# A four-layer graph network on one core: in layer 0 the first mixing takes unsplit float32 operands, two products change PSUM banks, and the steps stand in another order

**Profile.** One profiled execution on the slowest core, in us unless ns is written; L12 is line 12 of the kernel. 1 busy time (PEld: TensorE's weight loads), 2 busy tenths in 40 slices (PEclk: granted clock), 3 DMA queues, 4 the chain that ended last, 5 costly groups with the idle time before them and its releaser, 6 DMA issues.

```text
span 2570.6 us, 46797 instructions
## 1 busy us (share of the span) xinstructions
PE 2532.8 (99%) x13346; PEld 2151.5 (84%) x13346; DVE 1593.0 (62%) x3886; ACT 1453.9 (57%) x2714; POOL 1555.0 (60%) x2471
## 2 busy tenths in 40 slices
PE   7999999999999999999999999999999999999999
PEld 6778888888888888888888888888888887888887
DVE  7777777777777543333333335667676777677776
ACT  5455555555555554444444446666666666676665
POOL 7577666677666652222222225777777678887777
PEclk9999999999999999999999999999999999999999
DMA  4111111111111321111111112222212223434443
GB/s 136 54 58 45 40 47 39 43 44 40 43 39 45 105 80 58 45 59 43 61 43 61 43 65 80 84 79 97 97 65 98 93 86 108 151 129 147 150 144 121
DMA packets 146771, 196.91 MB, mean 77 GB/s; under 512 B 55571, under 2 KB 56595, under 8 KB 146710
## 3 DMA queue, kind: packets, MB, share of 16 engines
q1 hardware_dynamic: 138560, 183.55, 21.5%
q10 hardware_dynamic: 8150, 12.61, 1.6%
HBM read 129.00 MB, written 67.11 MB: 76 GB/s over the span
## 4 chain that ended last, share of the span: by engine, by line
PE 70%; issue 10%; POOL 9%; DVE 6%; ACT 3%; DMA 1%; ACTq 0%; POOLq 0%; DVEq 0%
PE ps L733 20%; PE ps L735 19%; PE ps L734 19%; PE ps L760 7%; PE ps L793 3%; POOL w_lo L1846 2%; POOL x_res L1991 2%; PE ps L750 1%; POOL normed L1977 1%; POOL rstd L1879 1%; DVE stats L1535 1%; ACT wide L1072 1%; ACT w_hi L1075 1%; POOL row_lo L1846 1%; PE ps L753 1%
## 5 line engine op out<-in xcount | busy, mean ns | idle before, releaser
L733 PE MATMUL ps<-w_hi,col_hi 128*128 128x512 f32 (+1 forms) x2024 | 801.7, 396 | 5.0 <-DVE w_lo L1409 1.5
L735 PE MATMUL ps<-w_hi,col_lo 128*128 128x512 f32 (+1 forms) x2024 | 778.2, 384 | 0.0
L734 PE MATMUL ps<-w_lo,col_hi 128*128 128x512 f32 (+1 forms) x2024 | 776.9, 384 | 0.0
L1409 DVE TENSOR_TENSOR col_lo<-ps,col_hi 128x512 fp32r<-128x512 f32 x448 | 298.4, 667 | 414.6 <-ACT col_hi L1075 412.6
L735 PEld LDWEIGHTS ps<-w_hi,col_lo 128*128 128x128 f32 x2024 | 380.9, 188 | 76.7
L733 PEld LDWEIGHTS ps<-w_hi,col_hi 128*128 128x128 f32 x2024 | 382.1, 189 | 74.4 <-issue 3.1
L734 PEld LDWEIGHTS ps<-w_lo,col_hi 128*128 128x128 f32 x2024 | 382.4, 189 | 67.4
L1075 ACT ACTIVATE col_hi<-ps 128x512 fp32r<-128x512 f32 x456 | 263.0, 579 | 230.6 <-PE ps L760 165.1
L733 PE MATMUL ps<-w_hi 128*128 128x512 f32 (+1 forms) x992 | 374.1, 377 | 11.1 <-DVE wide L1430 5.4
L1875 POOL TENSOR_TENSOR var_eps<-moments,eps_ln 128x1 f32<-128x1 f32 x256 | 50.6, 198 | 548.1 <-DVE moments L1426 541.2
L735 PE MATMUL ps<-w_hi,w_lo 128*128 128x512 f32 (+1 forms) x992 | 360.8, 364 | 0.0
(11 more groups left out here) (207 smaller groups left out, 4976.7 us busy)
## 6 DMA issues: line engine op xcount, KB each, us to landing
out<-x_res SPq DMA_DIRECT2D x256, 256.0 KB, 2.0
x_in<-out SPq DMA_DIRECT2D x192, 256.0 KB, 2.8
x_res<-out SPq DMA_DIRECT2D x128, 256.0 KB, 4.6
x_in<-x SPq DMA_DIRECT2D x64, 256.0 KB, 2.6
adj_in<-adj_t SPq DMA_DIRECT2D x96, 64.0 KB, 2.3
raw<-wk ACTq DMA_DIRECT2D x14, 256.0 KB, 4.6
raw<-w ACTq DMA_DIRECT2D x12, 256.0 KB, 2.6
raw<-w0a ACTq DMA_DIRECT2D x8, 256.0 KB, 5.0
```

The lines of the kernel that those rows point to most:

```text
L733: nc.tensor.matmul(out_ap, lhs_hi, rhs_hi, start=start, stop=False, **checks)
L734: nc.tensor.matmul(out_ap, lhs_hi, rhs_lo, start=False, stop=False, **checks)
L735: return nc.tensor.matmul(out_ap, lhs_lo, rhs_hi, start=False, stop=stop, **checks)
L1409: return V.tensor_tensor(out_ap, full, f32(hi), ALU.subtract)
```

**Old kernel.**

| | before |
|---|---|
| median of 3 runs | 2572.03 us (2570.35 to 2572.43) |
| the profiled execution | 2572.44 us, span 2570.6 us |
| PE (TensorE matmul) busy | 2532.8 us, 99% of the span, 13346 instructions |
| PEld (weight load) busy | 2151.5 us, 84% |
| DVE (VectorE) busy | 1593.0 us, 62% |
| ACT (ScalarE) busy | 1453.9 us, 57% |
| POOL (GpSimd) busy | 1555.0 us, 60% |
| granted TensorE clock, mean | 0.999 of full speed |

**Computes.**

```python
def hypergraph_conv(x, adj, W, b):
    H = (adj != 0).astype(x.dtype)            # incidence
    w = adj.reshape(N, -1)[:, :C]             # first row of adj
    xw = jnp.einsum('ncd,hd->nch', x, W)
    Dn = jnp.einsum('nce,ne->nc', H, w);  Dn = jnp.where(Dn > 0, 1.0 / Dn, 0.0)
    Be = H.sum(axis=1);                   Be = jnp.where(Be > 0, 1.0 / Be, 0.0)
    m = Be[:, :, None] * jnp.einsum('nce,nch->neh', H, xw)
    return Dn[:, :, None] * jnp.einsum('nce,neh->nch', H, m) + b

# layer 0
h = jnp.maximum(_layernorm(x), 0.0)
y = jax.nn.relu(hypergraph_conv(h, adj, W1, b1))      # 512 -> 1024
y = layer_norm(y, gamma, beta)
y = hypergraph_conv(y, adj, W2, b2)                   # 1024 -> 512
x = x + (y + h)
# layers 1, 2 and 3: a three-step GCN, a diffusion with attention, a mean aggregation,
# each as x = x + layer(relu(layernorm(x)), adj)
```

**Modification.**

- The first mixing (`adj0`) becomes four unsplit float32 matmuls of 128 columns for each tile, from `normed` and a float32 copy of M in `adj_in`, all in bank 0. It no longer uses bank 1, and no longer waits for the last mixing of the slot's previous tile to be read out; `lin1` and `p1`, `p2` now wait for that.
- ScalarE's and GpSimd's split of `normed` (`split`: `row_hi`, `row_lo`) is gone for all tiles; the steps `split` still in the lists do nothing. (The later layers never had this step.)
- The product of the incidence (`hyp`) goes to bank 0 and waits for `trb_lo` in place of `rowb_lo`; ScalarE copies it to `adj_in`. A new step `msplit` makes M_hi (ScalarE) and M_lo (VectorE) from that copy; the last mixing alone needs them. The last mixing (`adjb`) goes to bank 1.
- VectorE's read-out of the first mixing loses one operation of 128x512: there is no second half to add.
- The load of the next group's `adj_in` waits for the first mixings and `msplit` of the group in place of `w_sum`.
- The four lists of layer 0 are in another order; in the start of the program the `split` calls are gone. One weight split step on ScalarE waits for one thing more, a semaphore is folded into another.

The core of the diff (of the lists the first half of `order_seven`):

```diff
--- before.py
+++ after.py
...
 def order_seven():
     return [
-        ("p6", 0), ("resid", 0), ("adj0", 3), ("sumsplit0", 1), ("c11", 0), ("p5", 0), ("adj0c", 3), ("adj0hi", 3),
-        ("p7", 0), ("p3", 0), ("p4", 0), ("hprep_n", 0), ("s5", 0), ("relu0", 0), ("relu0", 1), ("c22", 0),
-        ("hprep_n", 1), ("p1", 1), ("p2", 1), ("sums0", 1), ("c12", 0), ("c21", 0), ("midnorm", 0), ("midnorm", 1),
-        ("q1", 1), ("mid", 0), ("mid", 1), ("p6", 1), ("s5", 1), ("seedb", 0), ("resid", 1), ("c11", 1), ("p5", 1),
-        ("resid", 2), ("hprep_n", 2), ("p7", 1), ("c22", 1), ("tra", 0), ("relu0", 2), ("c12", 1), ("p3", 1),
-        ("stats_n", 0), ("mid", 2), ("tra", 1), ("seedb", 1), ("resid", 3), ("p4", 1), ("trb", 0), ("midnorm", 2),
-        ("lina", 0), ("relu0", 3), ("lina", 1), ("seedb", 2), ("c21", 1), ("hprep_n", 3), ("tra", 2), ("seedb", 3),
-        ("binc_n", 0), ("mid", 3), ("linb", 0), ("midnorm", 3), ("stats_n", 1), ("trb", 1), ("binc_n", 1),
-        ("trb", 2), ("lina", 2), ("hyp_n", 0), ("adjb", 0), ("stats_n", 2), ("norm_n", 0), ("split_n", 0),
...
+        ("p6", 0), ("c11", 0), ("s5", 0), ("msplit", 0), ("msplit", 1), ("resid", 0), ("adj0", 3), ("c22", 0),
+        ("p5", 0), ("msplit", 2), ("sums0", 1), ("p7", 0), ("msplit", 3), ("c12", 0), ("p3", 0), ("p4", 0), ("p1", 1),
+        ("c21", 0), ("q1", 1), ("split_n", 0), ("resid", 1), ("sumsplit0", 1), ("relu0", 0), ("relu0", 1), ("p2", 1),
+        ("split_n", 1), ("mid", 0), ("p6", 1), ("seedb", 0), ("adj0c", 3), ("p5", 1), ("adj0hi", 3), ("p7", 1),
+        ("mid", 1), ("midnorm", 0), ("s5", 1), ("c11", 1), ("c22", 1), ("resid", 2), ("seedb", 1), ("tra", 0),
+        ("midnorm", 1), ("p3", 1), ("hprep_n", 0), ("hprep_n", 1), ("stats_n", 0), ("p4", 1), ("c12", 1), ("tra", 1),
+        ("hprep_n", 2), ("resid", 3), ("hprep_n", 3), ("relu0", 2), ("c21", 1), ("lina", 0), ("binc_n", 0),
+        ("trb", 0), ("relu0", 3), ("adj0hi_n", 0), ("split_n", 2), ("split_n", 3), ("mid", 2), ("adj0hi_n", 1),
...
                 if before >= 0:
                     groups_before = GROUPS if first(g) else g
                     if before == 0:
-                        sp.wait_ge(s0["w_sum"], groups_before)
+                        sp.wait_ge(s0["adj0"], groups_before * SLOTS)
+                        sp.wait_ge(s0["m_lo"], groups_before * SLOTS)
                     else:
...
-            def mix_transposed(t):
+            def mix_whole(t, rows, across):
 
                 for k in range(KB):
-                    at = ps[:, t, k // 2, (k % 2) * 2 * P:(k % 2 + 1) * 2 * P]
-
-                    nc.tensor.matmul(at, row_hi[:, t, k * P:(k + 1) * P],
-                                     adj_both[:, t, :, :].rearrange("p h n -> p (h n)"), start=k % 2 == 0, stop=False,
-                                     skip_group_check=True)
-                    last = nc.tensor.matmul(at[:, 0:P], row_lo[:, t, k * P:(k + 1) * P], adj_hi[:, t, :],
-                                            start=False, stop=True, skip_group_check=True)
-                return last
-
-            def mix_whole(t, rows):
-
-                for k in range(KB):
-                    last = nc.tensor.matmul(ps[:, t, 0, k * P:(k + 1) * P], rows[:, k * P:(k + 1) * P], adj_full(t),
+                    last = nc.tensor.matmul(ps[:, t, 0, k * P:(k + 1) * P], rows[:, k * P:(k + 1) * P], across,
                                             start=k == 0, stop=True, skip_group_check=True)
                 return last
...
                 if name == "hyp":
                     pe.wait_ge(s0["binc"], i)
                     if not first(g):
-                        pe.wait_ge(s0["rowb_lo"], i - SLOTS)
-                    nc.tensor.matmul(ps[:, t, 1, 0:P + 2], inc_t[:, t, :], binc_w[:, t, :], start=True, stop=False)
-                    nc.tensor.matmul(ps[:, t, 1, 0:P], inc_t[:, t, :], binc_lo[:, t, :], start=False, stop=True
+                        pe.wait_ge(s0["trb_lo"], i - SLOTS)
+                    nc.tensor.matmul(ps[:, t, 0, 0:P + 2], inc_t[:, t, :], binc_w[:, t, :], start=True, stop=False)
+                    nc.tensor.matmul(ps[:, t, 0, 0:P], inc_t[:, t, :], binc_lo[:, t, :], start=False, stop=True
                                      ).then_inc(s0["hyp"], 1)
                 if name == "adj0":
+                    pe.wait_ge(s0["m_full"], i)
                     pe.wait_ge(s0["d_sum"], i)
+                    pe.wait_ge(s["norm"], nl(0, g, t))
+                    mix_whole(t, normed[:, t, :], adj_in[:, t, :]).then_inc(s0["adj0"], 1)
+                if name == "lin1":
+                    pe.wait_ge(s0["adj0_lo"], i)
                     if not first(g):
                         pe.wait_ge(s["final"], i - SLOTS)
-                    pe.wait_ge(s["split_lo"], nl(0, g, t))
-                    mix_transposed(t).then_inc(s0["adj0"], 1)
-                if name == "lin1":
-                    pe.wait_ge(s0["adj0_lo"], i)
                     if first(g):
                         wait_split(pe, KB)
                     linear(0, t, PLACE[0][0])
...
                 if name == "adjb":
+                    pe.wait_ge(s0["m_lo"], i)
                     pe.wait_ge(s0["rowb_lo"], i)
-                    mix(0, t).then_inc(s0["adjb"], 1)
+                    mix(1, t).then_inc(s0["adjb"], 1)
...
-            def split(layer, g, t):
-
-                act.wait_ge(s["norm"], nl(layer, g, t))
-                if layer == 0 and not first(g):
-                    act.wait_ge(s0["adjb"], n(g, t) - SLOTS)
-                copy(row_hi[:, t, :], normed[:, t, :]).then_inc(s["split_hi"], 1)
-
             def hyper(g, name, t, i):
                 if name == "norm":
                     normalise(0, g, t)
-                if name == "split":
-                    split(0, g, t)
                 if name == "hyp":
 
                     act.wait_ge(s0["hyp"], i)
+                    act.wait_ge(s0["w_sum"], g + 1)
+                    copy(adj_in[:, t, :], ps[:, t, 0, 0:P]).then_inc(s0["m_full"], 1)
+                if name == "msplit":
+                    act.wait_ge(s0["m_full"], i)
                     if not first(g):
                         act.wait_ge(s0["adjb"], i - SLOTS)
-                    copy(adj_hi[:, t, :], ps[:, t, 1, 0:P]).then_inc(s0["m_hi"], 1)
+                    copy(adj_hi[:, t, :], adj_in[:, t, :]).then_inc(s0["m_hi"], 1)
                 if name == "adj0":
                     act.wait_ge(s0["adj0"], i)
                     if seven(g):
                         act.wait_ge(s0["tra"], i - SLOTS)
-                        copy(blocks(wide[:, t, 0:F]), halves(t)[0]).then_inc(s0["adj0_half"], 1)
+                        copy(wide[:, t, 0:F], ps[:, t, 0, :]).then_inc(s0["adj0_full"], 1)
                     else:
-                        copy(blocks(col_hi[:, t, :]), halves(t)[0]).then_inc(s0["adj0_hi"], 1)
+                        if not first(g):
+                            act.wait_ge(s0["linb"], i - SLOTS)
+                        copy(col_hi[:, t, :], ps[:, t, 0, :]).then_inc(s0["adj0_hi"], 1)
                 if name == "adj0c":
                     act.wait_ge(s0["adj0_full"], nf(g, t))
+                    act.wait_ge(s0["linb"], i - SLOTS)
                     copy(col_hi[:, t, own0(t)], wide[:, t, own0(t)]).then_inc(s0["adj0_hi"], 1)
...
-            def low_part(t, left, left_done, i):
-
-                V.tensor_tensor(blocks(left), halves(t)[0], blocks(f32(col_hi[:, t, :])), ALU.subtract).then_inc(left_done, 1)
-                dve.wait_ge(left_done, i)
-                return V.tensor_tensor(blocks(col_lo[:, t, :]), halves(t)[1], blocks(left), ALU.add)
 
...
                 if name == "hyp":
-                    dve.wait_ge(s0["m_hi"], i)
-                    lo_of(adj_lo[:, t, :], ps[:, t, 1, 0:P], adj_hi[:, t, :])
+                    dve.wait_ge(s0["m_full"], i)
                     if not first(g):
                         dve.wait_ge(s0["degree"], nd(g, t // 2) - 8)
-                    V.reduce_sum(deg[:, D_SUM, t:t + 1], ps[:, t, 1, P:P + 2], AX_X).then_inc(s0["d_sum"], 1)
-                if name == "adj0hi":
-                    if seven(g):
-                        dve.wait_ge(s0["adj0_half"], i)
-                        V.tensor_tensor(blocks(wide[:, t, 0:F]), halves(t)[1], blocks(wide[:, t, 0:F]), ALU.add
-                                        ).then_inc(s0["adj0_full"], 1)
-                    else:
-                        dve.wait_ge(s0["adj0_hi"], i)
-                        if not first(g):
-                            dve.wait_ge(s0["tra"], i - SLOTS)
-                        low_part(t, wide[:, t, 0:F], s0["adj0_half"], i).then_inc(s0["adj0_lo"], 1)
+                    V.reduce_sum(deg[:, D_SUM, t:t + 1], ps[:, t, 0, P:P + 2], AX_X).then_inc(s0["d_sum"], 1)
+                if name == "msplit":
+                    dve.wait_ge(s0["m_hi"], i)
+                    lo_of(adj_lo[:, t, :], adj_in[:, t, :], adj_hi[:, t, :]).then_inc(s0["m_lo"], 1)
```

(86 more changed lines are left out.)

**Outcome.** Slower: a run takes 0.86% more time than it did.

| | before | after |
|---|---|---|
| median | 2571.89 us (4 runs) | 2593.5 us (2592.52 to 2595.01, 4 runs) |
| ratio to before | | 1.0086, 95% interval 1.0068 to 1.0103 |
| profiled execution, span | 2572.44 us, 2570.6 us | 2594.19 us, 2592.4 us |
| PE busy | 2532.8 us | 2534.6 us |
| DVE, ACT, POOL busy | 1593.0, 1453.9, 1555.0 us | 1601.8, 1434.3, 1473.8 us |

The change makes the kernel 21.6 us slower, clear of the interval. GpSimd lost 81 us of work and ScalarE 20 us, VectorE's busy time did not fall although it has fewer operations, and PE has the same work and 20 us more idle time: (2592.4 - 2534.6) - (2570.6 - 2532.8) = 20.0 us.

A forecast was written before the change was run, and what follows sets the result against it. The prediction took layer 0 to be bound by TensorE (PE). Savings of 2 us (first mixing), 2.5 us (waits) and 1.5 us (start) summed to 6 us, 2572 - 6 = 2566 us, range 2555 to 2577 us.

The forecast's parts named there:

- PE is the bound in layer 0: Steady stretch of layer 0: PE busy 59.62 of 60 us, other engines at most 46.41; their saved work counts only where PE waits.
- the unsplit mixing costs about the same on PE: First mixing of layer 0: unsplit 1.35 us against split 1.38 us, over 64 tiles 2 us less.
- the first 60 us gain about 1.5 us: Start of the kernel: PE idles 14.2 us, 1.9 us put down to row_lo; without the split 1.5 us less.
- the waits for VectorE's scaled read-out: Layer 0's product of quarters: PE idles 5.4 us, about 0.4 us per group; 2 to 3 us of it to go.
- on the other side: Layer 0: other order or longer way of M costs PE 0.8 us net in 16 groups, 13 us, 2579 us; slower: chance 0.13.

**Why the prediction was wrong.**

The prediction was 6 us faster (2566 us, at most 2577 us); the kernel became 21.6 us slower (2593.5 against 2571.9 us, ratio 1.0086, interval 1.0068 to 1.0103). The main cause: the reordered list of steps put GpSimd's two residual adds of slot 1 (128x512, all in SBUF) beside the first two of VectorE's four quarter sums (128x256, two SBUF inputs each). While they overlap, an operation of 0.41 us on VectorE takes 1.51 us; the scaled read-out behind them in VectorE's queue comes late, and TensorE stands still for 2.03 to 2.13 us in each of twelve groups, 3 to 14: 25.3 us in all, of a total of 28.6 us of idle time ahead of these products, where it was 5.4 us. With nothing changed but the place of that residual step in GpSimd's program, the kernel took 2564.0 us, 29.5 us less. And the kernel before, with the same residual step moved to where it collides, took 2601.2 us, 29 us more than without (2572.1 us, measured again beside it).

The length of a group shows the same. The first of the sums in two groups, kernel after:

```profile
256.53 1.51 DVE L1463 TENSOR_TENSOR wide<-wide 128x256 f32<-128x256 f32 x1
...
311.25 1.51 DVE L1463 TENSOR_TENSOR wide<-wide 128x256 f32<-128x256 f32 x1
```

The same step in the kernel with the residual step moved:

```profile
255.06 0.41 DVE L1463 TENSOR_TENSOR wide<-wide 128x256 f32<-128x256 f32 x1
...
307.49 0.41 DVE L1463 TENSOR_TENSOR wide<-wide 128x256 f32<-128x256 f32 x1
```

One group takes 54.72 us with the collision and 52.43 us without; before the change it took 52.78 us (the sums at 260.33 and 313.11 us). 12 x (54.72 - 52.43) = 27.5 us, against 28.0 us between the two profiled executions (2594.2 and 2566.2 us) and 29.5 us between the medians. 12 x (54.72 - 52.78) = 23.3 us is the loss in these groups against before, and 1.4 us was won in the first 180 us, which leaves 21.9 us where the whole kernel lost 21.6 us. The agreement is closer than the working deserves: two of the distances in this execution of the kernel after were 1.2 us longer, with a granted clock of 0.86 over 482 to 494 us and over 530 to 542 us, and what gave as much back was not traced.

Step by step:

- That PE is the bound in layer 0, and that work taken off the others counts only where PE waits: this held. GpSimd lost 81 us of busy time, and the kernel still became slower.
- That the unsplit mixing costs about the same on PE, 64 x 0.03 = 2 us less: this held, with 1.35 us against 1.38 us around one mixing in the new trace.
- That the first 60 us gain about 1.5 us, since 1.9 us of idle time there was put down to `row_lo`: this came near in size by luck, and was read wrongly. PE was busy for 46.15 us of the first 60 us, after 45.76 us before, so 0.4 us was won there, and 1.4 us by 180 us (161.49 after 160.05 us). The 1.9 us are two waits that lie later in the kernel before:

```profile
146.61 0.36 PE L750 MATMUL ps<-adj_both,row_hi 128*128 128x256 f32 x1 [0.85 <-POOL row_lo L1846]
...
187.13 0.36 PE L750 MATMUL ps<-adj_both,row_hi 128*128 128x256 f32 x1 [1.05 <-POOL row_lo L1846]
```

- That the waits for VectorE's scaled read-out, 5.4 us in all, shrink by 2 to 3 us, since VectorE has less to do and one statistics step less stands ahead of the read-out: this step failed, and with it the sum. The wait grew to 28.6 us. The prediction looked at VectorE's queue ahead of the read-out of `p6`, for the product `p7`; that wait did go, but one product earlier, ahead of `p6` itself, a larger one came, which it had not looked at. And it took each operation's time for fixed, whoever else runs. The price stood in the trace of before: the four sums took 0.88, 0.41, 0.41 and 0.42 us, the first beside the end of a GpSimd add.
- That on the other side the new order could cost PE 0.8 us more than it saves in each of 16 groups, 2579 us: the right kind, but less than half its size, as the net cost was 54.72 - 52.78 = 1.94 us in each of twelve groups. The sum had a slip too: 13 us more than is saved gives 2572 + 13 = 2585 us, and 2579 us counts from 2566 us.

A rival reading, that `msplit` and a blocked `c22` ahead of the sums in VectorE's queue made the wait, falls as the main cause: moving the residual step left VectorE's queue as it was, and the wait was gone; and with the four `msplit` subtractions moved behind the late read-out instead, the kernel took 2598.7 us, 5 us more than with the change alone. It is right in something smaller: those four as one block of 1.5 us between two read-outs cost 7.4 us (2571.4 against 2564.0 us, the collision away in both).

So the changed kernel with that one residual step moved is 8 us faster than before (2564.0 against 2572.1 us, ratio 0.9973, interval 0.9963 to 0.9982). 12 x (52.78 - 52.43) = 4.2 us of that lie in the groups of the loop, about 1.3 us in the first 180 us, and the wait of 1.05 us for `row_lo` at 187 us is gone; the rest was not traced. How much of the 4.2 us is the unsplit mixing and how much the order was not separated by a run. By the prices around one mixing the form is worth 12 x 4 x 0.03 = 1.4 us, and the wait of 0.38 us ahead of `p7` that went in each group 12 x 0.38 = 4.6 us; together that is more than 4.2 us, so by these prices something else in the new order costs a little back, which no run shows.

**What to carry to other kernels.**

When a step moves in time, ask what runs on the other engines beside its new place, not only what stands ahead of it in its own queue. A VectorE operation with two SBUF inputs and a GpSimd operation that reads SBUF are to be kept apart when one of them is on the path: compare the same operation's durations across the trace (0.41 against 1.51 us here), as a sum of busy time hides it. And a new order can be repaired by one engine's list: moving one residual step on GpSimd turned 0.9% slower into 0.3% faster.

**What the runs showed of the hardware.**

The block depends on where the operands lie. VectorE's operations with one input in PSUM were not slowed beside GpSimd's adds. In the kernel after:

```profile
308.38 1.29 POOL L1909 TENSOR_TENSOR x_res<-x_in,normed 128x512 f32<-128x512 f32 x1 [0.34 <-issue]
...
308.46 0.75 DVE L1411 SCALAR_TENSOR_TENSOR wide<-ps,deg,vecs 128x512 f32<-128x512 f32 x1 [0.95 <-PE ps L731]
...
862.12 2.60 POOL L1822 TENSOR_TENSOR w_lo<-wide,w_hi 128x512 fp32r<-128x512 f32 x2 [1.76 <-ACT w_hi L1063]
...
864.79 0.74 DVE L1411 SCALAR_TENSOR_TENSOR wide<-ps,deg,vecs 128x512 f32<-128x512 f32 x1
```

The read-out beside GpSimd took 0.75 us, and the one that began after GpSimd's last operation had ended (862.12 + 2.60 = 864.72 us) took 0.74 us. That agrees with the Trainium skill, "SBUF — State Buffer", section "Who interferes with whom", by which a VectorE instruction with at most one SBUF input does not contend with GpSimd outside two-port modes.

Not expected: against a queue of GpSimd adds, VectorE does not lose once but once for each operation. With the four `msplit` subtractions moved behind the read-out, three of the sums in a row took 0.96, 1.51 and 1.51 us beside three adds of GpSimd (1.47 and 1.35 us for the two later ones, 1.30 us alone). So the two engines took turns, one operation each, and nearly all of the price fell on VectorE's short operations: 1.1 us on 0.41 us, against 0.05 to 0.17 us on 1.30 us.
